# Loop order of the two up-projections in a mixture-of-experts feed-forward, from chunk-outer to tile-outer, on 8 cores

## The chip, the cores and the metric

The kernel runs on the 8 cores of one Trainium2 chip. Each core works on one of the 8 sequences, with the same weights, and nothing is exchanged between them. The metric is the device time of the slowest core in microseconds (us), the median over several executions.

## What is computed

The input x has shape (8, 2048, 1024). The reference is a "macaron" block: half a feed-forward, a sparse attention, half a feed-forward, each behind a layernorm and each added to x.

```python
x = x + 0.5 * ffn(layernorm(x), gate_w, w1, w2, w3)
x = x + attn(layernorm(x), W_q, W_k, gain, bias, log_mix, log_scale)
x = x + 0.5 * ffn(layernorm(x), gate_w, w1, w2, w3)

def ffn(x, gate_w, w1, w2, w3):          # 8 experts, D_FF 2048, top 2
    probs = softmax(x @ gate_w.T)
    weights, idx = top_k(probs, 2); weights = weights / sum(weights)
    x1 = silu(einsum('td,efd->tef', x, w1))
    x3 = einsum('td,efd->tef', x, w3)
    out_all = einsum('tef,edf->ted', x1 * x3, w2)
    return sum over the two chosen experts of weight * out_all
```

All 8 experts are computed for all tokens, in the reference as in the kernel; an expert that was not chosen gets the weight 0.

## The kernel before

A core keeps x feature-major in SBUF (`x_fm`, 8 chunks c of 128 features, 2048 tokens, float32), and its layernormed copy in bfloat16 (`xn`). The tokens are cut into NJ = 4 tiles j of TW = 512, so one matmul is 128x128 weights against 128x512 data. PSUM has 8 banks (`ps0` to `ps7`), each holding one 128x512 float32 tile.

The program is: layernorm, gate, `ffn`, layernorm, attention, layernorm, gate, `ffn`, store. Each engine executes its instructions in the order in which `Prog.emit` was called for it; every wait is a semaphore count handed to `emit` by hand. There is one counter each for TensorE (PE), VectorE (VE) and ScalarE (SC), and a wait for a count also covers everything that the same engine finished before it.

`ffn` (line 521) loops over the 8 experts e. For each expert:

1. **The router weights.** Four matmuls with `sel` spread the expert's weight of every token over 128 partitions, in banks 0 and 1 by turns, and VectorE copies each to `c_rep` (line 535). The copies wait for `crep_free`, which frees `c_rep` from the expert before. The first up-projection of an expert waits until all four copies are done (`g1b`).
2. **Two halves of D_FF, each with 8 slices k of 128 hidden features.** For each k, POOL issues the loads of the w1 and w3 slices (lines 550 and 555) into two slots, each released by the last matmul that read it. Then 32 matmuls (8 chunks c times 4 tiles j) give x1 in banks 0 to 3, and 32 more give x3 in banks 4 to 7. Here a block of 32 is called an x1 block or an x3 block. ScalarE puts silu(x1) into `s1b` (line 588); VectorE multiplies x3 with `c_rep` (line 592) and that with silu(x1) (line 598), which gives tile j of slice k of `h_half`. These three are written for j = 0 to 3, behind both blocks. x1 of slice k waits until ScalarE has read bank 3 of slice k-1, and x3 until VectorE has read bank 7 of slice k-1.
3. **The down-projection of the half,** here called the w2 block: 4 slices of w2 (loaded at line 616), 4 tiles j, 2 output chunks: 32 groups of 8 matmuls, 256 in all. A group runs through the 8 slices k in one bank, and the groups take banks 4 to 7 by turns. A group waits for its bank and for `h_tile_last[j]`, the line-598 result of the last k for its tile j. VectorE adds each group to `x_fm` (line 636).

All matmuls are issued through the helper at line 230, so the profile names their line L230; the names of their inputs tell them apart. `s1b`, `x3b`, `h_half` and `c_rep` are all cut from one SBUF tensor, `arena`, and are called that in the profile. The queue of POOL is: w1 and w3 of each k, then the 4 loads of w2, then the next half.

Of the kernel before, what the change touches and what calls it, by code (L numbers as in the profile page):

```python
# [17 lines left out]
NCH = 8  # L18
NE = 8
NK = 8  # L20
NJ = 4
# [64 lines left out]
class Builder:  # L86
# [436 lines left out]
    def ffn(self, xn_cj, c_tok, eh_base):  # L523
        p, ps = self.p, self.ps
        last_evac = None
        tile_final = [[None] * NJ for _ in range(NCH)]
        for e in range(NE):
            crep_toks = []
            for j in range(NJ):
                bank = j % 2  # L530
                tm = self.mm(ps[bank][:, :], self.sel[:, e * 128:(e + 1) * 128],
                             self.c_em[:, j * TW:(j + 1) * TW], True, True,
                             waits=[c_tok, self.tok_sel, self.bank_free[bank]], inc="PE")
                ev = p.emit("vector",
                            lambda v, j=j, bank=bank: v.tensor_copy(  # L535
                                self.c_rep[:, j * TW:(j + 1) * TW], ps[bank][:, :]),
                            waits=[tm, self.crep_free], inc="VE")
                self.bank_free[bank] = ev
                crep_toks.append(ev)
            crep_ready = crep_toks[-1]  # L540
            for half in range(2):
                eh = eh_base + e * 2 + half
                h_tile_last = [None] * NJ
                for k in range(NK):
                    slot = (eh * NK + k) % 2
                    w1sl = self.w1p[:, slot * 1024:(slot + 1) * 1024]
                    w3sl = self.w3p[:, slot * 1024:(slot + 1) * 1024]
                    tok_w1 = p.emit(
                        "gpsimd",
                        lambda g, e=e, half=half, k=k, w1sl=w1sl: g.dma_start(  # L550
                            out=w1sl, in_=self.d_w1[e, half, k].rearrange("p c j -> p (c j)")),
                        waits=[self.w1_free[slot]], inc="W1a" if slot == 0 else "W1b")
                    tok_w3 = p.emit(
                        "gpsimd",
                        lambda g, e=e, half=half, k=k, w3sl=w3sl: g.dma_start(  # L555
                            out=w3sl, in_=self.d_w3[e, half, k].rearrange("p c j -> p (c j)")),
                        waits=[self.w3_free[slot]], inc="W3a" if slot == 0 else "W3b")
                    x1_stop = [None] * NJ
                    x3_stop = [None] * NJ
                    lastmm1 = lastmm3 = None  # L560
                    g1 = self.bank_free[3]
                    g1b = crep_ready if k == 0 else None
                    g3 = self.bank_free[7]
                    for c in range(NCH):
                        for j in range(NJ):
                            lastmm1 = self.mm(
                                ps[j][:, :], w1sl[:, c * 128:(c + 1) * 128],
                                self.xn[:, c * T + j * TW: c * T + (j + 1) * TW],
                                start=(c == 0), stop=(c == NCH - 1),
                                waits=[xn_cj[c][j], tok_w1, g1, g1b],  # L570
                                inc="PE" if c == NCH - 1 else None)
                            if c == NCH - 1:
                                x1_stop[j] = lastmm1
                    for c in range(NCH):
                        for j in range(NJ):
                            lastmm3 = self.mm(
                                ps[4 + j][:, :], w3sl[:, c * 128:(c + 1) * 128],
                                self.xn[:, c * T + j * TW: c * T + (j + 1) * TW],
                                start=(c == 0), stop=(c == NCH - 1),
                                waits=[xn_cj[c][j], tok_w3, g3],  # L580
                                inc="PE" if c == NCH - 1 else None)
                            if c == NCH - 1:
                                x3_stop[j] = lastmm3
                    for j in range(NJ):
                        s1sl = self.s1b[:, j * TW:(j + 1) * TW]
                        x3sl = self.x3b[:, j * TW:(j + 1) * TW]
                        ts1 = p.emit("scalar",
                                     lambda s, s1sl=s1sl, j=j: s.activation(  # L588
                                         s1sl, ps[j][:, :], AF.Silu),
                                     waits=[x1_stop[j], self.s1_free[j]], inc="SC")  # L590
                        tx3 = p.emit("vector",
                                     lambda v, x3sl=x3sl, j=j: v.tensor_tensor(  # L592
                                         x3sl, ps[4 + j][:, :],
                                         self.c_rep[:, j * TW:(j + 1) * TW], ALU.mult),
                                     waits=[x3_stop[j], crep_ready, self.x3_free[j]],
                                     inc="VE")
                        th = p.emit("vector",
                                    lambda v, k=k, j=j, s1sl=s1sl, x3sl=x3sl: v.tensor_tensor(  # L598
                                        self.h_half[:, k * T + j * TW: k * T + (j + 1) * TW],
                                        s1sl, x3sl, ALU.mult),  # L600
                                    waits=[ts1, tx3, self.h_free], inc="VE")
                        self.bank_free[j] = ts1
                        self.bank_free[4 + j] = tx3
                        self.s1_free[j] = th
                        self.x3_free[j] = th
                        h_tile_last[j] = th
                    self.w1_free[slot] = lastmm1
                    self.w3_free[slot] = lastmm3
                g = 0
                lastw2 = None  # L610
                for dp in range(4):
                    slot = (eh * 4 + dp) % 2
                    w2sl = self.w2p[:, slot * 2048:(slot + 1) * 2048]
                    tok_w2 = p.emit(
                        "gpsimd",
                        lambda g_, e=e, half=half, dp=dp, w2sl=w2sl: g_.dma_start(  # L616
                            out=w2sl, in_=self.d_w2[e, half, dp].rearrange("p k q -> p (k q)")),
                        waits=[self.w2_free[slot]], inc="W2a" if slot == 0 else "W2b")
                    for j in range(NJ):
                        for di in range(2):  # L620
                            d = dp * 2 + di
                            bank = 4 + g % 4
                            g += 1
                            tok = None
                            for k in range(NK):
                                tok = self.mm(
                                    ps[bank][:, :],
                                    w2sl[:, k * 256 + di * 128: k * 256 + (di + 1) * 128],
                                    self.h_half[:, k * T + j * TW: k * T + (j + 1) * TW],
                                    start=(k == 0), stop=(k == NK - 1),  # L630
                                    waits=[tok_w2, self.bank_free[bank], h_tile_last[j]],
                                    inc="PE" if k == NK - 1 else None)
                            lastw2 = tok
                            ev = p.emit(
                                "vector",
                                lambda v, d=d, j=j, bank=bank: v.tensor_tensor(  # L636
                                    self.x_fm[:, d * T + j * TW: d * T + (j + 1) * TW],
                                    self.x_fm[:, d * T + j * TW: d * T + (j + 1) * TW],
                                    ps[bank][:, :], ALU.add),
                                waits=[tok], inc="VE")  # L640
                            self.bank_free[bank] = ev
                            last_evac = ev
                            tile_final[d][j] = ev
                    self.w2_free[slot] = lastw2
                self.h_free = lastw2
            self.crep_free = last_evac
        return tile_final, last_evac

    def attention(self, xn_cj, xn_tok):
# [348 lines left out]
```

How the kernel before makes its waits and increments, by code:

```python
                def stream(eng, eng_name=eng_name):  # L65
                    own = {s: 0 for s in self.counts}
                    waited = {s: 0 for s in self.counts}
                    skip_own = False
                    for engine, fn, waits, inc, tok in self.steps:
                        if engine != eng_name:
                            continue
                        for s, v in waits:
                            if skip_own and s not in self.dma_sems and own[s] >= v:
                                continue
                            if waited[s] >= v:
                                continue
                            eng.wait_ge(sems[s], v)
                            waited[s] = v
                        instr = fn(eng)
                        if inc is not None:
                            instr.then_inc(sems[inc], 16 if inc in self.dma_sems else 1)
                            own[inc] = tok[1]
```

## Time and profile before

| | us |
|---|---|
| median of 3 executions | 6421.51 |
| lowest and highest of them | 6421.02, 6947.21 |
| the profiled execution's own time | 6420.99 |
| its span, slowest core (first to last instruction) | 6419.4 |
| spans of the 8 cores | 6415.2 to 6419.4 |
| mean granted TensorE clock of each core | 0.943 to 0.944 of full speed |
| TensorE matmuls busy | 5844.4 (91% of the span) |
| VectorE busy | 2203.1 (34%) |
| ScalarE busy | 767.4 (12%) |

The profiled execution's own time stands 1.6 us above its span, and 0.5 us below the median of the runs. Matmuls are pipelined and their ends are modelled: the busy time of a group is the union of its instructions' intervals, so how long a stretch took is read from where it starts and where the next one starts. PEld is the loading of the weights into the array, which runs beside the matmuls. A granted clock of 1.00 is 2.4 GHz and 0.50 is 1.2 GHz.

### The profile page before, as it was taken

The numbers are of one execution on the slowest core, as the hardware profiler recorded it, in microseconds if no ns is written. First come the engines' busy times: TensorE is split into PE (matmuls) and PEld (weight loads), VectorE is DVE, ScalarE is ACT, GpSimd is POOL, SyncE is SP. The second block draws the span as 40 slices with busy tenths as digits, with TensorE's granted clock in tenths as the row PEclk, the third lists the DMA queues.
The fourth block names the chain that finished last, engine by engine and source line by source line (L and its number), as shares of the span: only waits on it lengthen the run. The fifth ranks groups of instructions, "written<-read, shape, count | busy, mean of one in ns | idle before, by whom it ended". The sixth has DMA issues, their size and how long they took to land.

```text
span 6419.4 us, 69407 instructions; the slowest of 8 cores (6415.2 to 6419.4 us)
## 1 busy us (share of the span) xinstructions
PE 5844.4 (91%) x26222; PEld 2573.3 (40%) x26222; DVE 2203.1 (34%) x3865; ACT 767.4 (12%) x1540; POOL 346.1 (5%) x667
## 2 busy tenths in 40 slices
PE   4999999999999999994545499999999999999999
PEld 0444444444444444441212144444444444444444
DVE  4333333333333333333334433333333333333333
ACT  1111110100100010112222111111100010100010
POOL 0000000000000000000000000000000000000000
PEclk6999999999999999996667699999999999999999
DMA  2222222222222222220000022222222222222223
GB/s 60 33 37 37 40 40 40 37 35 37 39 37 38 37 38 37 39 39 0 1 0 1 0 39 32 38 37 40 40 40 33 37 38 37 38 38 39 37 38 84
DMA packets 95369, 222.73 MB, mean 35 GB/s; under 512 B 10820, under 2 KB 11076, under 8 KB 92996
## 3 DMA queue, kind: packets, MB, share of 16 engines
q0 software_dynamic: 92592, 201.52, 20.1%
q1 hardware_dynamic: 2452, 16.79, 0.7%
q8 instruction: 215, 3.52, 0.2%
q14 instruction: 110, 0.90, 0.0%
HBM read 411.34 MB, written 8.39 MB: 65 GB/s over the span
## 4 chain that ended last, share of the span: by engine, by line
PE 88%; DVE 6%; ACT 3%; issue 2%; DVEq 0%; DMA 0%; ACTq 0%; SPq 0%
PE ps L230 88%; DVE arena L398 1%; DVE xn L403 1%; PE ps L236 1%; ACT arena L332 1%; DVE arena L535 0%; DMA x_fm<-x 0%; DVE negmax L786 0%; ACT arena L790 0%; DVE arena L768 0%; DVE arena L592 0%; ACT arena L817 0%; DVE top L744 0%; ACT arena L687 0%; DVEq L768 0%
## 5 line engine op out<-in xcount | busy, mean ns | idle before, releaser
L230 PE MATMUL ps<-xn,w1p 128*128 128x512 bf16 x8192 | 1846.0, 384 | 15.1 <-DVE arena L535 15.1
L230 PE MATMUL ps<-xn,w3p 128*128 128x512 bf16 x8192 | 1809.9, 379 | 0.0
L230 PE MATMUL ps<-arena,w2p 128*128 128x512 bf16 x8192 | 1773.2, 379 | 26.5 <-DVE arena L598 26.5
L592 DVE TENSOR_TENSOR arena<-ps,arena 128x512 bf16<-128x512 f32 x1024 | 701.7, 685 | 2511.2 <-PE ps L230 2510.8
L230 PEld LDWEIGHTS ps<-xn,w1p 128*128 128x128 bf16 x8192 | 809.0, 99 | 1010.5 <-issue 68.3
L230 PEld LDWEIGHTS ps<-arena,w2p 128*128 128x128 bf16 x8192 | 799.3, 98 | 1000.4 <-issue 41.3
L230 PEld LDWEIGHTS ps<-xn,w3p 128*128 128x128 bf16 x8192 | 801.7, 98 | 966.5
L588 ACT ACTIVATE arena<-ps 128x512 bf16<-128x512 f32 x1024 | 528.7, 602 | 4754.1 <-PE ps L230 4754.0
L636 DVE TENSOR_TENSOR x_fm<-x_fm,ps 128x512 f32<-128x512 f32 x1024 | 700.9, 687 | 996.5 <-PE ps L230 996.5
L598 DVE TENSOR_TENSOR arena<-arena 128x512 bf16<-128x512 bf16 x1024 | 435.6, 425 | 109.3 <-DVE arena L592 3.2
L550 POOL DMA_DIRECT2D w1p<-w x256 | 136.5, 533 | 3092.2 <-PE ps L230 3048.1
L555 POOL DMA_DIRECT2D w3p<-w x256 | 136.9, 535 | 1214.6 <-PE ps L230 1205.8
L236 PE MATMUL ps<-identb,arena 128*128 128x128 bf16 x172 | 37.2, 267 | 163.6 <-DVE arena L804 116.4
L230 PE MATMUL ps<-arena 128*128 128x512 bf16 (+1 forms) x456 | 115.3, 404 | 58.0 <-DVE arena L768 49.2
L616 POOL DMA_DIRECT2D w2p<-w x128 | 68.0, 536 | 1731.6 <-PE ps L230 1731.4
L230 PE MATMUL ps<-xn,gwt 128*8 128x512 bf16 x64 | 26.5, 597 | 86.3 <-DVE arena L438 45.9
L230 PE MATMUL ps<-xn 128*128 128x512 bf16 x320 | 96.7, 471 | 3.7 <-ACT arena L723 3.7
L230 PEld LDWEIGHTS ps<-arena 128*128 128x128 bf16 (+1 forms) x456 | 44.1, 101 | 129.1 <-issue 87.2
L236 PEld LDWEIGHTS ps<-identb,arena 128*128 128x128 bf16 x172 | 17.2, 104 | 188.0 <-issue 183.8
L230 PE MATMUL ps<-x_fm,ones_f 128*1 128x512 f32 x192 | 84.8, 599 | 3.5 <-DMA x_fm<-x 3.5
L230 PE MATMUL ps<-arena,ones_b 128*1 128x512 bf16 x96 | 39.7, 559 | 45.1 <-ACT arena L332 45.1
L730 DVE TENSOR_TENSOR arena<-arena,tri 128x128 f32<-128x128 f32 x16 | 4.7, 292 | 209.0 <-ACT arena L723 209.0
(106 smaller groups left out, 887.6 us busy)
## 6 DMA issues: line engine op xcount, KB each, us to landing
w1p<-w POOLq DMA_DIRECT2D x256, 256.0 KB, 4.1
w3p<-w POOLq DMA_DIRECT2D x256, 256.0 KB, 4.2
w2p<-w POOLq DMA_DIRECT2D x128, 512.0 KB, 7.2
x_fm<-x SPq DMA_DIRECT2D x8, 1024.0 KB, 21.3
y<-x_fm SPq DMA_DIRECT2D x8, 1024.0 KB, 4.6
wqt<-wq POOLq DMA_DIRECT2D x1, 64.0 KB, 3.6
wkt<-wk POOLq DMA_DIRECT2D x1, 64.0 KB, 10.7
gbt<-gb SPq DMA_DIRECT2D x1, 8.0 KB, 1.8
```

Source lines behind the costliest of these rows:

```text
L230: t.matmul(out, lhsT, rhs, start=start, stop=stop),
L236: lambda t, out=out, in_=in_, ident=ident: t.transpose(out, in_, ident),
L332: lambda s, c=c: s.activation(self.x2buf, self.x_fm[:, c * T:(c + 1) * T], AF.Square),
L398: lambda v, sl_x=sl_x, sl_t=sl_t, j=j: v.tensor_tensor(self.lntmp[:, sl_t], self.x_fm[:, sl_x], ps[j][:, :], ALU.subtract),
L403: lambda v, sl_x=sl_x, sl_t=sl_t, j=j: v.tensor_tensor(self.xn[:, sl_x], self.lntmp[:, sl_t], ps[4 + j][:, :], ALU.mult),
L550: lambda g, e=e, half=half, k=k, w1sl=w1sl: g.dma_start(out=w1sl, in_=self.d_w1[e, half, k].rearrange("p c j -> p (c j)")),
L555: lambda g, e=e, half=half, k=k, w3sl=w3sl: g.dma_start(out=w3sl, in_=self.d_w3[e, half, k].rearrange("p c j -> p (c j)")),
L588: lambda s, s1sl=s1sl, j=j: s.activation(s1sl, ps[j][:, :], AF.Silu),
L592: lambda v, x3sl=x3sl, j=j: v.tensor_tensor(x3sl, ps[4 + j][:, :], self.c_rep[:, j * TW:(j + 1) * TW], ALU.mult),
L598: lambda v, k=k, j=j, s1sl=s1sl, x3sl=x3sl: v.tensor_tensor(self.h_half[:, k * T + j * TW: k * T + (j + 1) * TW], s1sl, x3sl, ALU.mult),
L616: lambda g_, e=e, half=half, dp=dp, w2sl=w2sl: g_.dma_start(out=w2sl, in_=self.d_w2[e, half, dp].rearrange("p k q -> p (k q)")),
L636: lambda v, d=d, j=j, bank=bank: v.tensor_tensor(self.x_fm[:, d * T + j * TW: d * T + (j + 1) * TW], self.x_fm[:, d * T + j * TW: d * T + ...
```

## The change

In `ffn`, both up-projection loops are turned around: tile j outside, chunk c inside. Bank 0 gets its 8 matmuls one behind the other, then bank 1, and so on. The semaphore counts of the ends, `x1_stop[j]` and `x3_stop[j]`, are those of the eighth matmul of each tile. The number of matmuls, the loads, the instructions of VectorE and ScalarE and their order stay. Besides, `crep_free` becomes the last reader of `c_rep` (the line-592 multiply of tile 3), where it was the last addition into `x_fm`.

```diff
--- before.py
+++ after.py
@@ -561,26 +561,24 @@
                     g1 = self.bank_free[3]
                     g1b = crep_ready if k == 0 else None
                     g3 = self.bank_free[7]
-                    for c in range(NCH):
-                        for j in range(NJ):
+                    for j in range(NJ):
+                        for c in range(NCH):
                             lastmm1 = self.mm(
                                 ps[j][:, :], w1sl[:, c * 128:(c + 1) * 128],
                                 self.xn[:, c * T + j * TW: c * T + (j + 1) * TW],
                                 start=(c == 0), stop=(c == NCH - 1),
                                 waits=[xn_cj[c][j], tok_w1, g1, g1b],
                                 inc="PE" if c == NCH - 1 else None)
-                            if c == NCH - 1:
-                                x1_stop[j] = lastmm1
-                    for c in range(NCH):
-                        for j in range(NJ):
+                        x1_stop[j] = lastmm1
+                    for j in range(NJ):
+                        for c in range(NCH):
                             lastmm3 = self.mm(
                                 ps[4 + j][:, :], w3sl[:, c * 128:(c + 1) * 128],
                                 self.xn[:, c * T + j * TW: c * T + (j + 1) * TW],
                                 start=(c == 0), stop=(c == NCH - 1),
                                 waits=[xn_cj[c][j], tok_w3, g3],
                                 inc="PE" if c == NCH - 1 else None)
-                            if c == NCH - 1:
-                                x3_stop[j] = lastmm3
+                        x3_stop[j] = lastmm3
                     for j in range(NJ):
                         s1sl = self.s1b[:, j * TW:(j + 1) * TW]
                         x3sl = self.x3b[:, j * TW:(j + 1) * TW]
@@ -604,6 +602,7 @@
                         self.s1_free[j] = th
                         self.x3_free[j] = th
                         h_tile_last[j] = th
+                        self.tx3_last = tx3
                     self.w1_free[slot] = lastmm1
                     self.w3_free[slot] = lastmm3
                 g = 0
@@ -643,7 +642,7 @@
                             tile_final[d][j] = ev
                     self.w2_free[slot] = lastw2
                 self.h_free = lastw2
-            self.crep_free = last_evac
+            self.crep_free = self.tx3_last
         return tile_final, last_evac
 
     def attention(self, xn_cj, xn_tok):
```

On TensorE, at the end of the last x3 block of a half and the start of its w2 block, the kernel before has this (ps4 to ps7 are the banks of tiles 0 to 3; w3p and w2p are the weight slots; W2a is the counter of the w2 load and VE that of VectorE):

```order
L230 MATMUL ps4<-xn,w3p 128x512
L230 MATMUL ps5<-xn,w3p 128x512
L230 MATMUL ps6<-xn,w3p 128x512
L230 MATMUL ps7<-xn,w3p 128x512
L230 MATMUL ps4<-arena,w2p 128x512 [waits W2a,VE]
L230 MATMUL ps4<-arena,w2p 128x512 x7
L230 MATMUL ps5<-arena,w2p 128x512 [waits VE]
L230 MATMUL ps5<-arena,w2p 128x512 x7
```

The first four rows stand there eight times, once for each chunk. The changed kernel has, in the same place:

```order
L230 MATMUL ps4<-xn,w3p 128x512 x7
L230 MATMUL ps5<-xn,w3p 128x512 x8
L230 MATMUL ps6<-xn,w3p 128x512 x8
L230 MATMUL ps7<-xn,w3p 128x512 x8
L230 MATMUL ps4<-arena,w2p 128x512 [waits W2a,VE]
L230 MATMUL ps4<-arena,w2p 128x512 x7
L230 MATMUL ps5<-arena,w2p 128x512 [waits VE]
L230 MATMUL ps5<-arena,w2p 128x512 x7
```

Tile 0 of x3 ended 3 matmuls ahead of the end of the block, and now ends 24 ahead of it; the w2 block has not moved and waits for the same instructions.

On VectorE, at the start of each later expert, the kernel before has this (the additions of the last w2 groups, the four copies to `c_rep`, the first multiply):

```order
L636 TENSOR_TENSOR x_fm<-x_fm,ps6 128x512 [waits PE]
L636 TENSOR_TENSOR x_fm<-x_fm,ps7 128x512 [waits PE]
L535 COPY arena<-ps0 128x512 [waits PE,VE]
L535 COPY arena<-ps1 128x512 [waits PE]
L535 COPY arena<-ps0 128x512 [waits PE]
L535 COPY arena<-ps1 128x512 [waits PE]
L592 TENSOR_TENSOR arena<-ps4,arena 128x512 [waits PE,VE]
```

And the changed kernel, whose lines are one or two lower in number:

```order
L635 TENSOR_TENSOR x_fm<-x_fm,ps6 128x512 [waits PE]
L635 TENSOR_TENSOR x_fm<-x_fm,ps7 128x512 [waits PE]
L535 COPY arena<-ps0 128x512 [waits PE]
L535 COPY arena<-ps1 128x512 [waits PE]
L535 COPY arena<-ps0 128x512 [waits PE]
L535 COPY arena<-ps1 128x512 [waits PE]
L590 TENSOR_TENSOR arena<-ps4,arena 128x512 [waits PE,VE]
```

The first copy no longer waits for VectorE's own counter. Nothing has changed places on VectorE, ScalarE, POOL or SyncE.

## Rows read from the trace of the kernel before

**Rows 1.** The page's head and its part 1, busy time of each engine.

```profile
span 6419.4 us, 69407 instructions; the slowest of 8 cores (6415.2 to 6419.4 us)
PE 5844.4 (91%) x26222; PEld 2573.3 (40%) x26222; DVE 2203.1 (34%) x3865; ACT 767.4 (12%) x1540; POOL 346.1 (5%) x667
```

**Rows 2.** The page's part 4, the chain that ended last.

```profile
PE 88%; DVE 6%; ACT 3%; issue 2%; DVEq 0%; DMA 0%; ACTq 0%; SPq 0%
```

**Rows 3.** The page's part 5: group | busy, mean ns of one | idle before, releaser.

```profile
L230 PE MATMUL ps<-xn,w1p 128*128 128x512 bf16 x8192 | 1846.0, 384 | 15.1 <-DVE arena L535 15.1
L230 PE MATMUL ps<-xn,w3p 128*128 128x512 bf16 x8192 | 1809.9, 379 | 0.0
L230 PE MATMUL ps<-arena,w2p 128*128 128x512 bf16 x8192 | 1773.2, 379 | 26.5 <-DVE arena L598 26.5
L592 DVE TENSOR_TENSOR arena<-ps,arena 128x512 bf16<-128x512 f32 x1024 | 701.7, 685 | 2511.2 <-PE ps L230 2510.8
...
L230 PEld LDWEIGHTS ps<-arena,w2p 128*128 128x128 bf16 x8192 | 799.3, 98 | 1000.4 <-issue 41.3
L230 PEld LDWEIGHTS ps<-xn,w3p 128*128 128x128 bf16 x8192 | 801.7, 98 | 966.5
...
L598 DVE TENSOR_TENSOR arena<-arena 128x512 bf16<-128x512 bf16 x1024 | 435.6, 425 | 109.3 <-DVE arena L592 3.2
```

**Rows 4.** The waits: who waited for whom, us in total, times, longest.

```profile
PE ps L230 <- DVE arena L535: 36.2, 46, 1.2
...
PE ps L230 <- DVE arena L598: 26.5, 32, 0.8
```

**Rows 5.** The timeline around the start of a w2 block: start, length, engine.

```profile
1124.18 7.07 PE L230 MATMUL ps<-xn,w3p 128*128 128x512 bf16 x32
1130.71 0.69 DVE L592 TENSOR_TENSOR arena<-ps,arena 128x512 bf16<-128x512 f32 x1 [9.21 <-PE ps L230]
1131.51 0.43 DVE L598 TENSOR_TENSOR arena<-arena 128x512 bf16<-128x512 bf16 x1
1131.85 0.69 DVE L592 TENSOR_TENSOR arena<-ps,arena 128x512 bf16<-128x512 f32 x1
...
1132.08 55.41 PE L230 MATMUL ps<-arena,w2p 128*128 128x512 bf16 x256 [0.83 <-DVE arena L598]
```

**Rows 6.** The timeline of three blocks in a row, PE alone.

```profile
1199.73 7.07 PE L230 MATMUL ps<-xn,w3p 128*128 128x512 bf16 x32
1206.64 7.07 PE L230 MATMUL ps<-xn,w1p 128*128 128x512 bf16 x32
1213.54 7.07 PE L230 MATMUL ps<-xn,w3p 128*128 128x512 bf16 x32
```

**Rows 7.** Busy time, granted clock, DMA share and GB/s of three stretches.

```profile
851.10:856.80 5.70, 5.70 (x14) 2.00 (x15) 0.00 (x0) 0.00 (x0) 0.00 (x0) 0.51 0.00 0
1191.10:1194.50 3.40, 3.36 (x9) 1.17 (x10) 0.00 (x0) 0.00 (x0) 0.00 (x0) 0.51 0.00 0
...
1132.10:1187.30 55.20, 55.20 (x256) 24.93 (x256) 24.05 (x37) 0.00 (x0) 3.17 (x6) 1.00 0.23 39
```

**Rows 8.** The timeline where two experts begin.

```profile
851.09 9.82 PE L230 MATMUL ps<-xn,w1p 128*128 128x512 bf16 x32 [0.94 <-DVE arena L535]
...
1187.42 0.60 PE L230 MATMUL ps<-arena,sel 8*128 8x512 bf16 x2
1187.60 0.69 DVE L636 TENSOR_TENSOR x_fm<-x_fm,ps 128x512 f32<-128x512 f32 x1 [0.69 <-PE ps L230]
1188.39 2.60 DVE L535 COPY arena<-ps 128x512 f32<-128x512 f32 x4
...
1191.14 8.75 PE L230 MATMUL ps<-xn,w1p 128*128 128x512 bf16 x32 [0.95 <-DVE arena L535]
```

**Rows 9.** The issue of the w2 loads, and the page's part 6.

```profile
1104.69 1.06 POOL L616 DMA_DIRECT2D w2p<-w  x2
...
w2p<-w POOLq DMA_DIRECT2D x128, 512.0 KB, 7.2
```

## The prediction

> **What bounds the kernel now.** I read the page's head first: TensorE is busy for 91% of the span, VectorE for 34% [rows 1]. The chain that ended last says the same for the path: 88% of it is TensorE [rows 2]. So a change counts only as far as it shortens TensorE's own work or the gaps between its matmuls. The costliest groups come next [rows 3]. Three groups of 8192 matmuls (w1, w3, w2) make up the two feed-forwards. The column at their right names their gaps: x1 waited 15.1 us in all for the copies at L535, x3 never, and w2 26.5 us for the second multiply at L598. The list of waits gives the number of times: the wait for L598 came 32 times and was never longer than 0.8 us [rows 4]. 2 feed-forwards times 8 experts times 2 halves are 32 w2 blocks, so each of them begins with that wait, and the mean (26.5 / 32 = 0.83 us) is the longest.
>
> The timeline shows one of these [rows 5]. The last x3 block starts at 1124.18. Block starts elsewhere are 6.91 us apart for 32 matmuls (1199.73, 1206.64, 1213.54), or 215.9 ns a matmul [rows 6]. The next matmul could then have started at 1124.18 + 6.91 = 1131.09. It started at 1132.08, so the true gap is 0.99 us; the 0.83 of the wait counts from the modelled end of the last matmul. In the gap VectorE does the tile-0 multiplies: it begins L592 at 1130.71 and ends L598 at 1131.94, and 0.14 us later TensorE goes on.
>
> **The change part by part: x3 with the tile outside.** Nothing is added or removed; every matmul is in the same block as before. What moves is the end of tiles 0, 1 and 2 in a block. Tile 0 of x3 used to end with its matmul at place 29 of 32, and now ends at place 8, which is 21 matmuls or 4.5 us earlier. VectorE's first multiply began at 1130.71, which is 0.48 us behind the start of that matmul (1124.18 + 28 x 0.2159 = 1130.22). In the new order it begins at about 1124.18 + 7 x 0.2159 + 0.48 = 1126.17, and the multiplies of tile 0 end at about 1127.4, 3.7 us ahead of the end of the block. The work for one tile takes VectorE 1.14 us (1130.71 to 1131.85 [rows 5]), and a tile of x3 now comes every 8 x 0.2159 = 1.73 us, so VectorE keeps up. The wait disappears: **32 x 0.99 = 31.7 us less**, all of it on TensorE's path.
>
> What is late next? Tile 3 of x3 ends with the block. Call the block's end B. VectorE reads bank 7 from B + 0.26 (a matmul start 0.22 before B, plus 0.48) to B + 0.95, and its last multiply ends about B + 1.5. The w2 block needs bank 7 for its fourth group, at B + 3 x 1.73 = B + 5.2, and tile 3 of h for its seventh, at B + 10.4. Slack is 4 us and more. The w2 weights were issued at 1104.69 and such a load lands after 7.2 us [rows 9], near 1112, 19 us ahead of their use, so a block that starts 1 us earlier doesn't meet them.
>
> **x1 with the tile outside.** ScalarE now reads tile after tile during the block instead of all four behind it. The x3 block waits for none of that, and the next x1 block waits for bank 3, which is read just behind the x1 block and is needed 6.9 us later. x3 had no idle time at all [rows 3]. I put this at 0. The weight slots are released by the last matmul of each block, at the same place, so POOL's queue of w1, w3 and w2 loads moves with the blocks and not within them.
>
> **A new weight for every matmul.** In the old order four matmuls in a row used the same 128x128 weights; in the new one no two do. That is the case whose cost the x1 and x3 rows cannot show, and the w2 row can. Before, as many weight loads as matmuls stand in both the w3 and w2 groups: 8192, of 98 ns each [rows 3]. A w2 block changes its weights with every matmul and stays in one bank for eight, as x1 and x3 will. It took from 1132.08 to the next matmul at 1187.42 [rows 5, 8]: 55.34 us for 256, or 216.2 ns each, against 215.9 for the old order. The difference, 0.3 ns, would be 16384 x 0.3 = 5 us at most, and belongs at least in part to the change of block. I take 0, with the bounds -5 and +5. The loads run beside the matmuls, and VectorE's reading of other banks runs beside the w2 block just as it will beside x3.
>
> The Trainium skill, TensorE: Matmul & The Clock Gate, in the part "What happens when you issue a matmul", says that weights typically stay put across many matmuls, so that one can load once and matmul repeatedly. By that rule the old order would load a quarter as often, and the new one would give this up. The trace differs here: a load stands beside each matmul of the old order too, and the measurement decides.
>
> **crep_free.** The first copy to `c_rep` follows the last addition in VectorE's queue either way, so it can't be moved ahead of it. What goes is the wait for VectorE's own counter. The last addition ends at 1187.60 + 0.69 = 1188.29 and the copy starts at 1188.39, 0.10 behind [rows 8]. Where VectorE doesn't wait for itself, the next instruction begins 0.09 before the end of the one ahead (L598 ends 1131.94, L592 starts 1131.85 [rows 5]). The matmul that feeds the copy started at 1187.42 and is in time. So each boundary gains up to 0.19 us, and TensorE waits there for the last copy, so it is on the path. There are 14 such boundaries (7 in each feed-forward): 14 x 0.19 = **2.6 us less**, bounds 0 and 2.7.
>
> **The clock at the start of an expert.** Between experts TensorE stands nearly idle for 3.7 us, and the x1 block behind it begins at half clock: 0.51 granted for 3.4 us in one case and for 5.7 us in another [rows 7]. The block's lengths are 8.75 and 9.82 us against 7.07 [rows 8, 6]. In this trace short and long take turns, 8 of each among 16 experts. The stall stays, so the slow stretch stays, but its start comes about 2.2 us earlier relative to the last one's, so I can't count on the taking of turns. Were all of them short, the kernel would gain 8 x 1.1 to 1.2 = 9 us; were all long, it would lose 9. A row doesn't decide it. I choose +5, half way to all long, as a judgement: it is the side on which I'd rather not claim a gain.
>
> **Sum.** 6421.0 (the profiled execution's own time, 0.5 under the median of the runs) - 31.7 - 2.6 + 5 = 6391.7, said as **6392 us**, or 0.46% less. That is within the 2% that a measurement of this kernel can tell from no change. With the bounds: 6421.0 - 31.7 - 2.7 - 9 - 5 = 6372.6 and 6421.0 - 31.7 + 9 + 5 = 6403.3.
>
> **The rivals.**
>
> *The gap only moves.* Something else holds the w2 block at the same place, or half the gap turns up in the next wait (bank 7, or the additions behind the multiplies). Then between nothing and half of the 32 us is gained: 6410 to 6426 with the clock term, say 6415. For it speaks only that gaps have a way of doing so; against it the 4 us of slack worked out above. Chance 4%.
>
> *The busy time of x1 and x3 comes down to that of w2.* The w1 and w3 groups are busy for 1846.0 and 1809.9 us, w2 with as many matmuls for 1773.2 [rows 3]. If the difference (72.8 + 36.7 = 109.5 us) came from switching banks with each matmul, the new order would win it as well: 6392 - 109 = 6283, 2.2% faster than before. Against it: the pitch of 215.9 ns is no longer than w2's 216.2. The excess of w3 is 256 blocks whose modelled end stands 0.16 us over the start of the next (7.07 - 6.91): 41 us, counted twice. That of w1 has the slow clock at 16 experts on top. Chance 2%. The Trainium skill, Perfetto Trace Analysis, "Identifying the Most-Contended Engine", says that matmul busy time is not a good measure because matmuls are pipelined; by that rule the 109 us are no time to win.
>
> *The slower side: weight changes that are not hidden.* If loading different weights each time held up the matmuls of x1 and x3, 12288 of them (three in four) would pay. At 98 ns, a whole load uncovered, that is 1204 us, or about 7600 us; for a loss of more than 2% (128 us on top of the 34 gained) 13 ns each would do, and the change would stop paying at 34 / 12288 = 2.8 ns. A first taste of it would be 20 ns each: 246 us, 6638 us. For it: no x1 or x3 row shows the new order. Against it: the w2 block, with 0.3 ns. Chance 3%.
>
> *A lower granted clock.* More varied weights in the array could make the chip grant less. The w2 block has that variety and its clock is 1.00 on this core [rows 7]; all cores have nearly the same mean. Chance 1%; its price is what the highest of the three runs shows, 6947. The Trainium skill, TensorE: Matmul & The Clock Gate, "Seeing it yourself", says that a peak-current limit takes a die to 13/16 once three of its cores run dense matmuls, and that it depends on the data. By that rule all matmul blocks here would be at 0.81 already; the trace shows 1.00 with eight cores at work, so it disagrees.
>
> **How the numbers follow.** The forecast holds 90%. Its own range, 6373 to 6403, is widened to **6372 to 6410** for the layernorms and the attention, whose phases at low clock are met at other moments. Faster by over 2% is the busy-time rival, 0.02. Slower by over 2% is the weight changes and the lower clock, 0.04. Within 2% is the rest, 0.94.
>
> **What would show it right or wrong.** In the changed profile the 32 waits of TensorE for the second multiply (now L596) are gone, the w2 groups' idle time is near 0, and a w2 block starts 6.9 us behind the start of its last x3 block. Each block still takes 6.91 us from start to start; if x1 and x3 blocks take longer, the weight changes cost. VectorE's waits for TensorE before L590 turn from 256 long ones into 1024 short ones, of about 0.6 us within a block. The first copy at L535 starts just before the end of the last addition. The clock term shows in the 16 first x1 blocks: so many near 8.7 and so many near 9.9. The forecast is wrong if the w2 block still waits, if the distance of blocks isn't 6.91, or if the time lies above 6410.

## The result, and the profile after

The ratio of the changed kernel's time to that of the kernel before is 0.9922, with a 95% interval of 0.9894 to 0.9950. Against 6421.5 us that is 6371 us (6353 to 6389). The sign was right and so was "within 2%", but the forecast of 6392 was too high, and 6371 lies just under the range, whose lower end was 6372. The nine fastest executions of the changed kernel took 6376.6 to 6382.2 us and the seven fastest of the kernel before 6420.7 to 6421.5: 39 to 45 us less by these. So 6371 is 5 us below the fastest execution that was seen, all nine lie inside the range, and how far the total missed depends on which of the two is taken; the traces show more surely which term was off. The medians over all runs of this series (6750.68 us against 6939.74) can't be used for this, because in many executions of either kernel some cores ran at a lower clock, cores 0 to 3 in the profiled one too; what follows reads the cores that were not touched, core 7 wherever one is named.

The granted clock and span of cores 3 to 7 of the changed kernel:

```profile
core 3: 7316.0 us, clock 0.812
core 4: 6369.7 us, clock 0.945
core 5: 6369.2 us, clock 0.946
core 6: 6378.5 us, clock 0.943
core 7: 6369.7 us, clock 0.946
```

Core 7 had a span of 6419.4 us before, so it is 49.7 us faster. The groups of core 7, which answer to [rows 3] (group | busy, mean ns | idle before, releaser):

```profile
L230 PE MATMUL ps<-xn,w1p 128*128 128x512 bf16 x8192 | 1834.1, 383 | 15.1 <-DVE arena L535 15.1
L230 PE MATMUL ps<-xn,w3p 128*128 128x512 bf16 x8192 | 1809.9, 379 | 0.0
L230 PE MATMUL ps<-arena,w2p 128*128 128x512 bf16 x8192 | 1773.3, 379 | 0.0
...
L230 PEld LDWEIGHTS ps<-arena,w2p 128*128 128x128 bf16 x8192 | 801.6, 98 | 966.5
L230 PEld LDWEIGHTS ps<-xn,w3p 128*128 128x128 bf16 x8192 | 801.5, 98 | 966.6
```

Three things are to be seen. The idle time of w2 is gone, 26.5 us before and 0.0 now. The busy time of w3 is what it was to a tenth of a microsecond, so here a new weight for every matmul costs nothing that shows. And w1, in which nothing was to change, is busy for 1834.1 us where it was 1846.0: 11.9 us less. That is the part which the forecast had with the wrong sign.

The timeline of core 7 at the first w2 block shows why its wait is gone; it answers to [rows 5]:

```profile
276.12 7.07 PE L230 MATMUL ps<-xn,w3p 128*128 128x512 bf16 x32
...
278.11 0.69 DVE L590 TENSOR_TENSOR arena<-ps,arena 128x512 bf16<-128x512 f32 x1 [7.41 <-PE ps L230]
278.91 0.42 DVE L596 TENSOR_TENSOR arena<-arena 128x512 bf16<-128x512 bf16 x1
279.84 0.69 DVE L590 TENSOR_TENSOR arena<-ps,arena 128x512 bf16<-128x512 f32 x1 [0.51 <-PE ps L230]
...
283.02 55.42 PE L230 MATMUL ps<-arena,w2p 128*128 128x512 bf16 x256
283.29 0.69 DVE L590 TENSOR_TENSOR arena<-ps,arena 128x512 bf16<-128x512 f32 x1 [0.51 <-PE ps L230]
284.09 0.42 DVE L596 TENSOR_TENSOR arena<-arena 128x512 bf16<-128x512 bf16 x1
```

Tile 0 is ready at 278.91 + 0.42 = 279.33, and TensorE begins the w2 block at 283.02, 6.90 us behind the start of the x3 block. VectorE now waits 7.41 us for tile 0 and 0.51 us for each of the other three, where it did all four in a row, and its last multiply ends at 284.51, 1.49 us into the w2 block.

The timeline where the second expert begins (its first x1 block starts at 507.65), which answers to [rows 8]:

```profile
504.13 0.60 PE L230 MATMUL ps<-arena,sel 8*128 8x512 bf16 x2
504.31 0.69 DVE L635 TENSOR_TENSOR x_fm<-x_fm,ps 128x512 f32<-128x512 f32 x1 [1.04 <-PE ps L230]
504.91 2.60 DVE L535 COPY arena<-ps 128x512 f32<-128x512 f32 x4
```

The first copy starts at 504.91, 0.09 us before the addition ends (504.31 + 0.69 = 505.00), where it was 0.10 behind it: 0.19 us, as forecast.

Two later expert starts in the same trace show the third thing. Each has the same idle times ahead of it, to 0.01 us:

```profile
842.56 0.37 PE L230 MATMUL ps<-arena,sel 8*128 8x512 bf16 x1 [1.01 <-DVE arena L535]
843.16 0.41 PE L230 MATMUL ps<-arena,sel 8*128 8x512 bf16 x1 [0.23 <-DVE arena L535]
844.51 9.85 PE L230 MATMUL ps<-xn,w1p 128*128 128x512 bf16 x32 [0.94 <-DVE arena L535]
...
1853.86 0.37 PE L230 MATMUL ps<-arena,sel 8*128 8x512 bf16 x1 [1.01 <-DVE arena L535]
1854.46 0.37 PE L230 MATMUL ps<-arena,sel 8*128 8x512 bf16 x1 [0.23 <-DVE arena L535]
1855.78 7.07 PE L230 MATMUL ps<-xn,w1p 128*128 128x512 bf16 x32 [0.95 <-DVE arena L535]
```

One block takes 9.85 us and the other 7.07, the length of every block at full clock. The busy time and granted clock of stretches behind three starts (the columns are PE, PEld, DVE, ACT, POOL, then the granted clock, the DMA share and GB/s):

```profile
507.70:508.80 1.10, 1.10 (x6) 0.51 (x7) 0.00 (x0) 0.00 (x0) 0.00 (x0) 1.00 0.00 0
508.90:512.20 3.30, 3.30 (x9) 1.21 (x8) 0.00 (x0) 0.60 (x1) 0.00 (x0) 0.50 0.00 0
844.50:850.10 5.60, 5.59 (x14) 2.03 (x15) 0.00 (x0) 0.60 (x1) 0.00 (x0) 0.50 0.02 3
1855.80:1859.20 3.40, 3.40 (x16) 1.54 (x17) 0.00 (x0) 0.60 (x1) 0.00 (x0) 1.00 0.02 5
```

In the block at 507.65 the clock is still full for 1.1 us and then at half for 3.3; in that at 844.51 it is at half from the start, for 5.6 us; in that at 1855.78 it never falls. So the same pause leads to half clock for 5.6 us in one case and to none in another. For each of the 16 first x1 blocks I take the distance from its start to the start of its x3 block, less the 6.91 us of a block at full clock, and call it the extra time. On core 7 of the kernel before it went in turns of about 1.7 and 2.9 us, was never under 1.5, and came to 36.0 us in all. In the changed kernel five of the 16 are 0, and the sum is 24.1.

### The profile page after: what moved, and what is told of

Read it like the earlier page. It is cut to its first block, busy times and chain, and to the rows that moved or that the text cites. A ratio compares the mean times of both kernels' runs of the same rounds, so it can differ in the third digit from the quotient of the medians.

```text
span 7316.0 us, 69393 instructions; the slowest of 8 cores (6369.2 to 7316.0 us)
## 1 busy us (share of the span) xinstructions
PE 6780.8 (93%) x26222; PEld 2793.8 (38%) x26222; DVE 2277.6 (31%) x3865; ACT 850.3 (12%) x1540; POOL 346.0 (5%) x667
## 4 chain that ended last, share of the span: by engine, by line
PE 91%; DVE 4%; ACT 2%; issue 1%; DVEq 0%; DMA 0%; ACTq 0%; SPq 0%
PE ps L230 90%; DVE arena L398 1%; DVE xn L403 1%; PE ps L236 1%; ACT arena L332 1%; DVE arena L535 1%; DMA x_fm<-x 0%; DVE negmax L785 0%; ACT arena L789 0%; DVE arena L767 0%; ACT arena L816 0%; DVE top L743 0%; ACT arena L686 0%; DVEq L767 0%; DVE arena L753 0%
## 5 line engine op out<-in xcount | busy, mean ns | idle before, releaser
L230 PE MATMUL ps<-xn,w1p 128*128 128x512 bf16 x8192 | 2139.7, 428 | 15.1 <-DVE arena L535 15.1
L230 PE MATMUL ps<-xn,w3p 128*128 128x512 bf16 x8192 | 2109.0, 424 | 0.0
L230 PE MATMUL ps<-arena,w2p 128*128 128x512 bf16 x8192 | 2082.4, 426 | 0.0
L230 PEld LDWEIGHTS ps<-xn,w1p 128*128 128x128 bf16 x8192 | 877.5, 107 | 1233.7 <-issue 1024.5
L230 PEld LDWEIGHTS ps<-arena,w2p 128*128 128x128 bf16 x8192 | 873.9, 107 | 1202.9 <-issue 1015.9
L230 PEld LDWEIGHTS ps<-xn,w3p 128*128 128x128 bf16 x8192 | 871.2, 106 | 1193.9 <-issue 977.3
L586 ACT ACTIVATE arena<-ps 128x512 bf16<-128x512 f32 x1024 | 611.3, 597 | 5533.3 <-PE ps L230 5533.3
L230 PE MATMUL ps<-arena 128*128 128x512 bf16 (+1 forms) x456 | 134.6, 458 | 54.7 <-DVE arena L767 48.9
```

The source lines that it names most:

```text
L230: t.matmul(out, lhsT, rhs, start=start, stop=stop),
L586: lambda s, s1sl=s1sl, j=j: s.activation(s1sl, ps[j][:, :], AF.Silu),
```

## The experiments

Each was read on core 7. The column "extra" is the sum of the extra time over the 16 first x1 blocks. The column "expert" is the time from the first x1 block of one expert to that of the next, less the extra time of the first of the two: it has the clock's part taken out, and within one trace it is the same to 0.02 us at 11 or more of the 14 places. It is the sharpest measure of an edit here.

| kernel | span, us | idle of w2, us | extra, us | expert, us |
|---|---|---|---|---|
| before | 6419.4 | 26.5 | 36.0 | 337.31 |
| changed | 6369.7 | 0.0 | 24.1 | 335.14 |
| e1, x3 turned | 6369.4 | 0.0 | 19.9 | 335.33 |
| e2, x1 turned | 6417.6 | 26.5 | 33.7 | 337.30 |
| e3, crep_free | 6409.5 | 26.8 | 32.0 | 337.12 |
| e4, loops without crep_free | 6370.0 | 0.0 | 19.8 | 335.33 |
| e5, changed + 9 matmuls | 6404.5 | 0.0 | 29.3 | 336.80 |
| e6, before + 6 matmuls | 6419.8 | 26.5 | 19.6 | 338.19 |
| e9, changed + 3 matmuls | 6372.7 | 0.0 | 16.9 | 335.50 |
| e7, router work early | 6322.7 | 0.0 | 3.8 | 333.21 |
| e8, e7 with the old loops | 6355.7 | 26.8 | 4.1 | 335.19 |

An expert has two w2 blocks. The loop order is worth 337.31 - 335.33 = 1.98 us an expert, twice the 0.99 of the prediction, and `crep_free` 335.33 - 335.14 = 0.19, also as predicted. Nearly all the rest of a difference between two spans is extra time, and stretches outside the experts that differ from run to run: the first x1 block of the program starts between 170.76 us (changed) and 173.18 us (e5), though all these kernels are the same up to there.

### Which edit does it: e1 to e4

e1 is the kernel before with only this:

```diff
-                    for c in range(NCH):
-                        for j in range(NJ):
+                    for j in range(NJ):
+                        for c in range(NCH):
                             lastmm3 = self.mm(
```

> Only the x3 loop is turned; x1 and crep_free as before. My theory: the x3 order alone frees tile 0 of h in time, so the idle time of the w2 groups falls from 26.5 us to 0 and each of 32 w2 blocks starts 0.99 us earlier (31.7 us in all); blocks stay 6.91 us apart. The slow-clock time at the 16 first x1 blocks, 36 us before and 24 us after on core 7, depends on the distance between expert starts (1.98 us shorter here) and can come out anywhere between 15 and 40 us, some blocks without any of it. Undisturbed cores 6366 to 6392 us. Rival: x1's order carries part of the gain, then the w2 groups keep 10 us or more of idle time and cores stay above 6395 us.

Measured: core 7 at 6369.4 us, the idle time of w2 at 0. Its w2 group reads:

```profile
L230 PE MATMUL ps<-arena,w2p 128*128 128x512 bf16 x8192 | 1773.3, 379 | 0.0
```

All of the wait is gone with x3 alone, so x1's order carries none of it. An expert takes 335.33 us, as in e4 with both loops turned. The rival falls.

e2 turns the x1 loop alone, in the same way (`lastmm1`).

> Only the x1 loop is turned. My theory: nothing waits for the earlier ends of x1, so the w2 groups keep 26.5 us of idle time in 32 waits, blocks stay 6.91 us apart, the first x1 blocks keep their turns of 1.7 and 2.9 us extra, and undisturbed cores are within 3 us of before, 6415 to 6420. Rival (a bank change or a weight change has a cost of its own): blocks of x1 move away from 6.91 us; 0.1 us a block would be 26 us.

Measured: 6417.6 us, the w2 wait as before. The x1 and x3 blocks in its timeline:

```profile
1198.93 7.07 PE L230 MATMUL ps<-xn,w3p 128*128 128x512 bf16 x32
1205.83 7.07 PE L230 MATMUL ps<-xn,w1p 128*128 128x512 bf16 x32
1212.74 3.62 PE L230 MATMUL ps<-xn,w3p 128*128 128x512 bf16 x16
```

The turned x1 block takes 6.91 us from start to start (1205.83 to 1212.74), like one in the old order. Turning x1 is worth nothing, and its new weight for each matmul costs nothing. An x1 block that changes its weights 32 times has the pitch of one that changes them 8 times.

e3 is the kernel before with only the `crep_free` edit:

```diff
+                        self.tx3_last = tx3
...
-            self.crep_free = last_evac
+            self.crep_free = self.tx3_last
```

> Only crep_free is the last reader. My theory: the first copy at each of 14 boundaries starts 0.19 us earlier, 2.7 us in all, and the clock pattern stays or shifts a little: undisturbed cores 6411 to 6418. Rival (the wait cost nothing because the copy is queued behind the addition): start of the copy is unchanged, 0.10 us behind the addition, cores 6415 to 6420.

Measured: 6409.5 us on core 7, and 6407.6 to 6409.5 on cores 4 to 7, faster than either theory had it. TensorE's idle time ahead of the router matmuls of core 7, in the groups of e3:

```profile
L230 PE MATMUL ps<-arena,sel 8*128 8x512 bf16 x64 | 23.3, 405 | 20.0 <-DVE arena L535 18.7 <-DVE arena L516 1.3
```

Before it was 22.3 us, so this part is 2.3 us. From expert to expert it is 337.31 - 337.12 = 0.19 us, 2.7 in 14. Of the 9.9 us on core 7, 4.0 more are extra time (36.0 to 32.0). The 3 us that are left over lie outside the experts: the first x1 block of all starts at 171.73 instead of 172.31, and the stretch with the attention, from the last expert start of the first feed-forward to the first of the second, is 2.8 us shorter beyond these two terms. The edit changes nothing there, and why it is shorter was not looked into.

e4 is the changed kernel with `self.crep_free = last_evac`.

> Both loops turned, crep_free as before. My theory: as with x3 alone, w2 idle time 0, and the distance between expert starts is 0.19 us longer than in the changed kernel, so that the sum of the extra time of the first x1 blocks may differ; without that term it is 2.7 us slower than the changed kernel. Undisturbed cores 6366 to 6392 us. Rival: crep_free carries the unexpected 12 us; then the extra time of the first blocks is again 33 to 37 us and cores are at 6383 to 6390.

Measured: 6370.0 us, 0.3 us above the changed kernel, though it lacks the 2.7 us: its extra time is 19.8 instead of 24.1, 4.3 us less. So crep_free does not carry the 12 us; the rival falls. e1 and e4 agree with each other to 0.6 us, so `crep_free` and its 2.7 us are hidden in the total of the changed kernel by the extra time.

### What sets the extra time: e5, e6, e9

These put n matmuls ahead of each expert's router matmuls, into a bank that nobody reads:

```diff
                 self.h_free = lastw2
+            for _ in range(9):
+                self.mm(ps[2][:, :], self.identb, self.xn[:, 0:TW], True, True,
+                        waits=[self.bank_free[2]])
             self.crep_free = self.tx3_last
```

> The changed kernel with 9 extra 128x512 matmuls into the unused bank 2 ahead of each expert's router matmuls (their results are read by nobody). They take 9 x 0.216 = 1.94 us per expert, 31 us in 16, and bring the distance between expert starts back to nearly that of the kernel before. My theory (the slow stretch depends on when an expert starts, not on the loop order): the first x1 blocks again take turns of about 1.7 and 2.9 us extra, 33 to 37 us in all, none of them 0; undisturbed cores 6408 to 6416. Rival (the new loop order itself keeps the clock up): blocks with no extra time remain, the sum stays near 24, cores 6397 to 6403.

Measured: core 7 at 6404.5 us, cores 4 to 7 between 6401.9 and 6404.5. The sum is 29.3 us, and none of the 16 is 0: they are 2.17, 1.65, 1.38, 2.94 and so on. My theory had "none of them 0" right, and the turns of 1.7 and 2.9, the sum of 33 to 37 and the span of 6408 to 6416 wrong. The rival had the sum near 24 and blocks without extra time, which is wrong too. The working: 9 x 0.216 x 16 = 31.1 us added, 4.3 us less idle time ahead of the router matmuls (20.0 to 15.7, since the last addition ends while the added matmuls run), 5.2 us more extra time. That makes 32.0, and 34.8 was measured; 2.4 of the difference lie ahead of the first expert (173.18 against 170.76), where the two kernels are the same.

e6 does the same with 6 matmuls to the kernel before, whose loops and `crep_free` stay.

> The kernel before, its loops unchanged, with 6 extra matmuls of that kind per expert, 1.30 us each time, 21 us in 16. That changes the distance between expert starts so that it should meet the clock as the changed kernel does. My theory: some first x1 blocks have no extra time, the sum falls from 36 to between 20 and 33 us, and undisturbed cores are at 6424 to 6438 us, less than the 6440 that 21 us of added work would give. Rival (loop order): the turns of 1.7 and 2.9 stay, the sum is 33 to 37, cores 6437 to 6441.

Measured: core 7 at 6419.8 us, where it was 6419.4 without the 96 added matmuls. The sum fell from 36.0 to 19.6, and six of the 16 are 0. The direction is that of my theory, the size is more: I had put the sum at 20 or more and the cores at 6424 to 6438 us, and they took 6415.3 to 6426.7. The timeline where the second expert begins:

```profile
508.39 1.46 PE L230 MATMUL ps<-xn,identb 128*128 128x512 bf16 x6
509.79 0.60 PE L230 MATMUL ps<-arena,sel 8*128 8x512 bf16 x2
511.18 0.37 PE L230 MATMUL ps<-arena,sel 8*128 8x512 bf16 x1 [0.80 <-DVE arena L535]
511.78 0.37 PE L230 MATMUL ps<-arena,sel 8*128 8x512 bf16 x1 [0.23 <-DVE arena L535]
513.10 7.07 PE L230 MATMUL ps<-xn,w1p 128*128 128x512 bf16 x32 [0.94 <-DVE arena L535]
```

The x1 block at 513.10 runs at full clock in the old loop order. So the blocks without extra time are no property of the new order, and the rival falls. The pause here is 0.4 us shorter than before (0.80 against 1.20 us at the third router matmul), which this run can't tell from the moved start. e9 and the changed kernel can: in the changed kernel the pause is the same at 844.51 and at 1855.78, and the outcome isn't.

e9 puts 3 such matmuls into the changed kernel.

> The changed kernel with 3 extra matmuls ahead of each expert's router matmuls, 0.65 us each time; their wait for the last addition gets shorter by up to 0.4 us, so each expert start moves by 0.25 us or a little more. My theory: the sum of the extra time of the first x1 blocks changes by an amount that the added work doesn't explain, and lies between 15 and 40 us; undisturbed cores 6360 to 6392. Rival (the sum follows the loop order): 22 to 33 us again as in the changed kernel and cores at 6373 to 6386.

Measured: core 7 at 6372.7 us, with 3 x 16 matmuls (10.4 us) more than the changed kernel, and only 3.0 us slower. The sum is 16.9 us, the lowest of the kernels that have the pause, with 0 in six blocks. Cores 4 to 7 are at 6369.0 to 6372.7, inside the range of my theory and under the rival's, which falls.

e5 and e9 make the cleanest pair. Both have the changed loops and the same idle time of TensorE at the expert starts (15.7 us ahead of the router matmuls and 15.1 ahead of x1), and they differ only in 9 or 3 matmuls ahead of each pause; one has 29.3 us of extra time and no block at 0, the other 16.9 and six. The other cores say the same: on cores 4 to 7 it is 28.2 to 29.3 us in e5, with no block at 0, and 16.0 to 16.9 in e9. In the kernel before it is 33.5 to 37.0 us on all eight cores with no block at 0, and in e6, with the same loops, 18.0 to 26.0 with three to seven. Added work moved the sum up in e5 and down in e6 and e9. So the sum doesn't follow the loop order. That it follows the moments at which the pauses fall is what is left: it fits all runs, and the starts within one trace, but the moment was never varied alone, and at which moments a pause brings half clock is not shown.

### Without the pause: e7 and e8

e7 uses what the `crep_free` edit permits: the router matmuls and copies of expert e + 1 go into the third w2 slice of the second half of expert e, one for each tile j.

```diff
                             last_evac = ev
                             tile_final[d][j] = ev
+                        if half == 1 and e + 1 < NE and dp == 2:
+                            self.crep_free = self.tx3_last
+                            crep_ready = spread(e + 1, j)
```

`spread(e, j)` is the matmul and the copy of lines 530 to 537; only expert 0 still does its four at its start.

> The changed kernel, with the four router matmuls and copies of the next expert moved into the third w2 slice of the expert before, which crep_free = last reader permits: banks 0 and 1 are unused there and VectorE is idle for 1.04 us in each 1.73. My theory: TensorE's pause of 3.5 us at 14 expert starts shrinks to the 4 small matmuls inside the block (0.9 us), 37 us less, and with no pause there is no slow clock at 14 of 16 first x1 blocks, some 20 to 25 us less: undisturbed cores 6305 to 6320, about 0.9% under the changed kernel. Rival (the clock falls whatever the pause, or VectorE's copies hold up the additions): the extra time of the first blocks stays and cores are at 6330 or above.

Measured: 6322.7 us on core 7 and 6321.7 to 6325.1 on all eight, 47.0 us under the changed kernel and 96.7 under the kernel before; its two fastest executions took 6326.8 and 6329.9 us, against 6420.7 to 6422.3 for the three fastest of the kernel before on the same chip. It beats both, as expected, and is 3 us or so above the range of my theory. Its timeline around one early router matmul and at the next expert's start:

```profile
480.91 0.38 PE L230 MATMUL ps<-arena,sel 8*128 8x512 bf16 x1
...
481.23 3.63 PE L230 MATMUL ps<-arena,w2p 128*128 128x512 bf16 x16
481.69 0.68 DVE L533 COPY arena<-ps 128x512 f32<-128x512 f32 x1
...
484.79 0.38 PE L230 MATMUL ps<-arena,sel 8*128 8x512 bf16 x1
...
485.11 3.63 PE L230 MATMUL ps<-arena,w2p 128*128 128x512 bf16 x16
...
506.68 7.07 PE L230 MATMUL ps<-xn,w1p 128*128 128x512 bf16 x32
```

From 481.23 to 485.11 are 3.88 us for 16 matmuls and one router matmul; 16 at full pace take 3.45. So a router matmul costs 0.43 us inside the block and not the 0.22 that I had taken. For 14 x 4 of them that is 12 us more, about the distance from the middle of my range. The idle time ahead of x1 and of the router matmuls fell from 15.1 + 20.0 to 1.9 + 2.3 us, and the extra time from 24.1 to 3.8, what is left being the two expert 0, which still have the pause.

e8 is e7 with both loops as in the kernel before.

> The router matmuls and copies early as in e7, but both up-projection loops with the chunk outside as in the kernel before. With hardly any slow clock at expert starts in either, the difference to e7 (6322.7 us on core 7) is that of the loop order alone. My theory: 32 waits for the second multiply are back, 32 x 0.99 = 31.7 us: cores at 6352 to 6357 us, w2 idle time 26.5 us, extra time of the first x1 blocks 0 in 14 of 16. Rival (the new order gains or loses something besides the wait, as with 16384 weight changes): the difference is off 31.7 by more than 3 us.

Measured: 6355.7 us on core 7, 33.0 us above e7, and 26.8 us of w2 idle time, in 32 waits:

```profile
PE ps L230 <- DVE arena L599: 26.8, 32, 1.2
```

This is the cleanest measure of the loop order by the span, since the extra time is 4.1 and 3.8 us and hardly differs. 33.0 us is 1.3 us from the 31.7 that the prediction worked out, within the 3 us that would have spoken for the rival. From expert to expert the difference is 335.19 - 333.21 = 1.98 us, or 31.7 in 16; what is over lies outside the experts.

## Why the prediction was right or wrong

**The wait for the second multiply: right.** The term of 31.7 us was measured as 33.0 (e8 less e7), and as 1.98 us an expert, 31.7 in 16, in each of the pairs e8 and e7, before and e4. The 32 waits went away with x3 alone (e1), and nothing new became late. The steps hold to the hundredth where the trace shows them: VectorE's first multiply was put 1.99 us behind the start of the x3 block (7 x 0.2159 + 0.48), and stands there (278.11 - 276.12); its last one was put at B + 1.5 and ends at B + 1.49. One sign was put wrongly: VectorE does not wait 1024 times for about 0.6 us, but for each block once for long (7.41 us in the timeline above) and three times for 0.51 us.

**x1 turned, and a new weight for every matmul: right.** Both were put at 0. Blocks still take 6.91 us and w3's busy time is 1809.9 us before and after; e2 agrees. With that the slower rival, weight changes that are not hidden, falls.

**The busy-time rival: falls.** w3 stays at 1809.9 us, so the excess over w2 wasn't time. The 11.9 us that w1 lost are the clock's, since e1, e4 and e6, with different loop orders, lost more of it.

**crep_free: right.** 0.19 us at each boundary, in e3 as in the changed kernel against e4, so 2.7 us in 14.

**The clock at the start of an expert: wrong.** This is the step that failed. It said: "The stall stays, so the slow stretch stays", took short and long as the only outcomes, bounded the term by -9 and +9, and chose +5 by judgement. It measured -11.9. There is a third outcome, no slow stretch at all, in five of 16 starts on core 7, which the trace of before did not contain in any of its 16, though it showed that the outcome depended on the moment. With the pause unchanged the bound should have reached from that outcome to all long: -36 to +9 us. On core 7 the forecast's terms give 6419.4 - 29.3 = 6390.1 us against 6369.7 measured; 16.9 of these 20.4 us are the difference between +5 and -11.9. Why five starts kept the full clock in this order and none before is known only so far as e5, e6 and e9 go: the loop order doesn't decide it. That the nine fastest executions lie only 10 to 15 us below 6392 is in part luck, since the metric takes the slowest core, as the next part shows.

**What is left.** On core 7 the terms are -31.7, -2.7 and -11.9, together -46.3, of the -49.7 measured. Of the rest, 1.6 us lie ahead of the first expert, whose first x1 block starts at 170.76 where it was 172.31, within the 2.4 us by which that moment differs between runs; and 1.9 us lie in the stretch with the attention. There the prediction had expected phases at low clock to be met at other moments. The metric takes the slowest of 8 cores, and cores 4 to 7 of the changed kernel lie between 6369.2 and 6378.5, where they lay between 6415.2 and 6419.4. Most of this spread is extra time: 33.0 us on core 6 and 21.9 on core 5, where it was 37.0 and 35.4. On core 6, the slowest of the four, the clock term is thus -4.0 and not -11.9.

**The rule on the peak-current limit.** The prediction said that the trace, at 1.00 with eight cores at work, disagreed with the Trainium skill, TensorE: Matmul & The Clock Gate, "Seeing it yourself". That was too strong. Three stretches of up-projection blocks, with core 3 of the changed kernel, core 7 in the same execution, and core 3 of the kernel before:

```profile
190.00:240.00 50.00, 50.00 (x192) 20.73 (x191) 13.10 (x24) 7.17 (x12) 2.78 (x6) 0.81 0.23 32
...
190.00:240.00 50.00, 50.00 (x233) 22.70 (x232) 15.64 (x28) 8.96 (x15) 3.69 (x7) 1.00 0.25 39
...
190.00:240.00 50.00, 50.00 (x233) 22.70 (x232) 14.79 (x29) 8.26 (x16) 3.69 (x7) 1.00 0.30 41
```

The first is at 0.81, the page's 13/16; the others, with all eight cores at work as well, are at 1.00. So the page's state occurs in this case and isn't always there, and nothing here ties it to the change.

## What to carry to other kernels

Where an engine's next stage waits for the first tile of a block, make that tile end first: with the tile loop outside, VectorE's work hides behind the rest of the block, and the gain here was the gap, times the blocks, to within a few per cent. A short pause of TensorE can cost more than its length, since it can bring a stretch at half clock, and here the same pause did and didn't; so price that term from none to all, and don't credit a loop order with it. Better, take the pause away: moving 4 small matmuls and copies into a block with idle VectorE gave 47 us, more than the loop order did. To tell such terms apart, compare distances within a trace with the clock's part taken out, and not totals: two edits of 0.19 and 1.98 us an expert could be read to 0.01 us that way.

## What was not expected of the hardware

The same pause of TensorE, 3.5 us with four small matmuls in it, was followed by half clock for 5.6 us at 844.51 and by full clock at 1855.78 of one trace. Ninety-six matmuls (20.7 us of work) added to the kernel before left core 7's span where it was, 6419.8 against 6419.4 us: 16.4 us of extra time and 5.6 us of idle time went away with them. A lone 8x512 router matmul between two groups of full ones costs 0.43 us, twice the pitch of a full matmul.
